# Reordering the end of the attention stage of an attention + mixture-of-experts kernel: products of the residual network, copies and rank products in another order on three engines

## The edit

On PE the first up product of residual batch 0 moves ahead of the values of batch 15, and its second between the turn of batch 14 and the output projection of batch 15. The rank of batch 13 stands behind two blocks of those values instead of one. All up products of batch 1 now come before the rank of batch 14, and the down blocks of batch 0 stand around the turn and the logits of batch 15. On ACT the copies `o_copy` and `xnT_copy` come before the two bias copies, and `res_high` of batch 2 before the last `xnT_copy`. On DVE `res_low` of batch 2 moves ahead of the gate of batch 15. No operation is added or taken out.

```diff
--- before.py
+++ after.py
@@ -542,29 +542,30 @@
                 scores(1, 1, (3,))
                 for i in range(1, NB):
                     step(i, i % 2)
-                values(NB - 1, 1, (0,))
+                pe.wait_ge(prob_ready, J * NB)
+                res_up(pe, 0, 0, 0)
+                values(NB - 1, 1, (0, 1))
                 rank(NB - 3, 1)
-                values(NB - 1, 1, (1, 2, 3))
+                values(NB - 1, 1, (2, 3))
                 turn_xn(NB - 2, 0)
+                res_up(pe, 0, 0, 1)
                 out_proj(NB - 1, 1)
                 logits(NB - 2, 0)
-                pe.wait_ge(prob_ready, J * NB)
+                res_up(pe, 0, 0, 2)
+                res_up(pe, 0, 0, 3)
                 for c in range(IC):
-                    res_up(pe, 0, 0, c)
+                    res_up(pe, 1, 1, c)
                 rank(NB - 2, 0)
-                res_up(pe, 1, 1, 0)
-                res_up(pe, 1, 1, 1)
-                turn_xn(NB - 1, 1)
-                res_up(pe, 1, 1, 2)
-                logits(NB - 1, 1)
-                res_up(pe, 1, 1, 3)
                 pe.wait_ge(res_loaded, 16)
                 pe.wait_ge(prep_w, 3)
                 pe.wait_ge(probT_ready, J * NB)
                 res_down(pe, 0, 0, 0, 0)
+                turn_xn(NB - 1, 1)
+                res_down(pe, 0, 0, 0, 1)
+                logits(NB - 1, 1)
+                res_down(pe, 0, 0, 0, 2)
+                res_down(pe, 0, 0, 0, 3)
                 rank(NB - 1, 1)
-                for j in range(1, J):
-                    res_down(pe, 0, 0, 0, j)
                 for c in range(IC):
                     res_up(pe, 2, 0, c)
                     res_down(pe, 1, 1, 1, c)
@@ -665,15 +666,15 @@
                 normalise(NB - 2, 0)
                 gate_exp(NB - 3, 1)
                 act.wait_ge(bias_loaded, 16)
+                o_copy(NB - 1, 1)
+                xnT_copy(NB - 2, 0)
                 bias_in(act, 0, 0)
                 bias_in(act, 1, 1)
-                o_copy(NB - 1, 1)
-                xnT_copy(NB - 2, 0)
                 for c in range(IC):
                     res_gelu(act, 0, 0, c)
                 normalise(NB - 1, 1)
+                res_high(act, 2, 0)
                 xnT_copy(NB - 1, 1)
-                res_high(act, 2, 0)
                 bias_in(act, 2, 2)
                 for c in range(IC):
                     res_gelu(act, 1, 1, c)
@@ -919,9 +920,9 @@
                 gate(NB - 2, 0)
                 norm_bias(NB - 1, 1)
                 slots(NB - 2, 0)
+                res_low(ve, 2, 0)
                 gate(NB - 1, 1)
                 slots(NB - 1, 1)
-                res_low(ve, 2, 0)
                 coefs_after(NB - 2, 0)
                 coefs_after(NB - 1, 1)
                 ve.wait_ge(slot_step, SS * NB)
```

## What the kernel has to compute

```python
qkv = einsum('bsd,de->bse', x, w_qkv) + b_qkv;  q, k, v = split(qkv, 3)
attn = softmax(q @ k.T / sqrt(128))
x = layernorm(x + (attn @ v) @ w_proj + b_proj)
residual = x.reshape(S, M)
attn_out = layer_norm(residual, attn_nw, attn_nb)
combine, dispatch = top1_gate(attn_out, wg, capacity)     # slot = rank of the token in its expert
dispatched = einsum('sec,sm->ecm', dispatch, attn_out)
h = gelu(einsum('ecm,emi->eci', dispatched, inter_w) + inter_b)
moe_out = einsum('sec,ecm->sm', combine, einsum('eci,eim->ecm', h, output_w) + output_b)
res_mlp_out = gelu(attn_out @ res_inter_w + res_inter_b) @ res_output_w + res_output_b
coef = softmax(attn_out @ res_coef)
x = layernorm(x + res_mlp_out * coef[:, :1] + moe_out * coef[:, 1:] + residual)
```

## The kernel as it stood

| what | value |
|---|---|
| median of 3 runs | 408.49 us (408.38 to 408.94) |
| the profiled execution: its time, its span | 408.79 us, 407.0 us |
| PE busy, share of the span | 391.4 us, 96% |
| DVE / ACT / POOL busy | 329.6 / 310.5 / 281.9 us |
| mean granted PE clock | 0.995 of full |
| PE's share of the chain of waits | 72% |
| PE idle between 175 and 240 us | 3.29 us of 65 |

### Profiler output for the unedited kernel

The page is one execution under the profiler, slowest core; times in us unless marked ns, Lnnn a source line. Parts: engine busy times, 40 slices in busy tenths (PEclk is TensorE's granted clock), DMA queues, the critical chain, the costliest instruction groups (busy, mean ns, idle before and its releaser), DMA issues.

```text
span 407.0 us, 8067 instructions
## 1 busy us (share of the span) xinstructions
PE 391.4 (96%) x2279; PEld 314.0 (77%) x2279; DVE 329.6 (81%) x1157; ACT 310.5 (76%) x641; POOL 281.9 (69%) x292
## 2 busy tenths in 40 slices
PE   8999999999999999988999999999999999999991
PEld 7667777777677777756888888888877899999991
DVE  4858888878888888886439999999996468998994
ACT  4888687888887778878858888888877776877761
POOL 3255787888888878775730666666657739999993
PEclk9999999999999999999999999999999999999998
DMA  7771255552121111400034133343111043334312
GB/s 231 268 268 50 80 183 176 175 172 66 42 66 47 44 35 33 136 5 9 11 95 143 44 108 92 93 119 96 57 40 46 15 129 102 106 105 134 128 52 78
DMA packets 27086, 39.48 MB, mean 97 GB/s; under 512 B 4718, under 2 KB 10861, under 8 KB 27042
## 3 DMA queue, kind: packets, MB, share of 16 engines
q1 hardware_dynamic: 22512, 34.58, 26.6%
q0 software_dynamic: 4096, 4.08, 3.4%
q10 hardware_dynamic: 434, 0.31, 0.3%
HBM read 22.16 MB, written 21.23 MB: 107 GB/s over the span
## 4 chain that ended last, share of the span: by engine, by line
PE 72%; POOL 7%; issue 6%; ACT 6%; DVE 5%; DMA 2%; POOLq 0%; SPq 0%; DVEq 0%; ACTq 0%
PE bank L183 11%; PE bank L433 8%; POOL slots_dram L255 5%; PE bank L1064 4%; PE bank L1056 4%; PE bank L1066 4%; PE bank L1054 4%; PE bank L1055 4%; PE bank L1065 4%; PE bank L473 3%; PE bank L165 3%; PE bank L167 3%; PE bank L166 3%; PE bank L422 3%; ACT rows L602 2%
## 5 line engine op out<-in xcount | busy, mean ns | idle before, releaser
L1180 POOL DMA_INDIRECT moe_dram<-e_out,s_in x64 | 67.9, 1062 | 50.6 <-ACT e_out L1119 34.5
L255 POOL DMA_INDIRECT slots_dram<-rows,slot_all x64 | 63.2, 988 | 27.7 <-issue 15.5
L183 PEld LDWEIGHTS bank<-res_out,h 128*128 128x128 f32 x448 | 57.6, 191 | 4.4
L172 ACT ACTIVATE h<-bank,vecs 128x512 f32<-128x512 f32 x64 | 43.3, 684 | 21.4 <-PE bank L167 21.4
L433 PE MATMUL bank<-probT,x_in 128*128 128x512 f32 x128 | 57.9, 594 | 0.9 <-issue 0.8
L183 PE MATMUL bank<-res_out,h 128*128 128x128 f32 x448 | 58.2, 275 | 0.0
L596 ACT ACTIVATE prob<-bank,nmax 128x512 f32<-128x512 f32 x64 | 43.2, 686 | 18.0 <-DVE nmax L719 18.0
L1108 ACT ACTIVATE h<-bank,vecs 128x512 f32<-128x512 f32 x64 | 43.9, 689 | 10.4 <-PE bank L1056 7.5
L1378 POOL TENSOR_SCALAR res<-y,mean,rs 128x128 f32<-128x128 f32 x56 | 48.1, 869 | 2.4 <-issue 2.0
L1221 DVE TENSOR_TENSOR hL<-h,hH 128x512 fp32r<-128x512 f32 x64 | 45.9, 717 | 2.2
L622 ACT ACTIVATE probT<-bank 128x512 f32<-128x512 f32 x64 | 35.6, 593 | 11.0 <-PE bank L473 10.6
(11 more groups left out here) (187 smaller groups left out, 1024.0 us busy)
## 6 DMA issues: line engine op xcount, KB each, us to landing
slots_dram<-empty_t SPq DMA_DIRECT2D x4, 1056.0 KB, 8.7
s_in<-slots_dram SPq DMA_DIRECT2D x16, 264.0 KB, 2.8
xt_in<-x_T SPq DMA_DIRECT2D x16, 256.0 KB, 3.6
x_in<-x_tok SPq DMA_DIRECT2D x16, 256.0 KB, 2.8
moe_dram<-zero_t SPq DMA_DIRECT2D x4, 1024.0 KB
moe<-moe_dram SPq DMA_DIRECT2D x16, 256.0 KB, 2.8
out<-res SPq DMA_DIRECT2D x14, 256.0 KB, 2.0
wi_in<-inter_w SPq DMA_DIRECT2D x8, 256.0 KB, 3.2
```

What stands on the lines that cost most here:

```text
L172: act.activation(h2[:, u, c], psum[c][:], ACT.Gelu_apprx_tanh, bias=res_bias[:, c:c + 1])\
L183: mm = pe.matmul(R, h2[:, u, c, j * P:(j + 1) * P], res_out[:, c], start=False, stop=(c == IC - 1), skip_group_check=True)
L255: po.indirect_dma_start(out=slots_dram, out_offset=bass.IndirectOffsetOnAxis(ap=slot_all[:, b, j:j + 1], axis=0), in_=rows[:, b, j], in_of ...
L1180: po.indirect_dma_start(out=moe_dram, out_offset=bass.IndirectOffsetOnAxis(ap=s_in[:, t % RING, j, D:D + 1].bitcast(U32), axis=0), in_=e_o ...
```

## Expected

It took the last batch's chain through four scatters and the first expert tile's load as the bound, not PE's work. Gains of 0.46 and 0.1 to 0.2 us made about 0.6 us: 407.9 us, range 407.1 to 409.4.

## Timing with the edit

The kernel now needs 0.58% more time.

The kernel after the change takes 411.64 us (median of 6 runs, 410.81 to 412.56) against 408.72 us before (408.38 to 410.29): ratio 1.0058, 95% interval 1.0042 to 1.0073. It is slower by 0.6%. The ratio is not the quotient of the two medians, which is 1.0071: by the ratio 2.4 us are lost, by the medians 2.9 us. The profiled execution took 410.81 us with a span of 409.0 us, 2.0 us over that of before. A second measurement of three rounds gave 1.0035 (1.0020 to 1.0049), which is 1.4 us.

What follows compares the result with a forecast made beforehand.

Steps and rivals of the forecast that it cites:

- the chain of the last batches: Values of the last batch through slot numbers, scatters and first expert tile load: slots, scatters and tile about 0.6 us earlier.
- the longer wait of TensorE: Before the first expert tile: residual work done 3 us earlier, into a wait of about 3.5 us instead of 0.79.
- the strongest way to a slower kernel: PE's clock falls in the long tile wait; first expert products run at half speed, about 409.8 us; slower had chance 0.20.
- The price: First products of the experts at half speed after a clock fall: about 409.8 us, against the predicted 407.9 us.
- The 409.8 us: Forecast kernel time if PE's clock falls in the tile wait and the first expert products run at half speed.
- The first part: Output projection of batch 15 starts at about 185.05 instead of 185.51 us: 0.46 us gained, carried to the last norm.
- The second part: Turn and logits of batch 15 wait a little less behind the down blocks: 0.1 to 0.2 us more gained.
- The four gelus: On their earlier table load they start earlier and end at about 190.4 us, just in time for batch 14's rank.
- the sum: Total of the chain's gains: slots, scatters and tile about 0.6 us earlier, which the experts, full of PE work, keep.
- the late rank of batch 14: Behind all up products of batch 1: from 191.00 to about 191.15 us, costing nothing while the last slots come later.

Runs made afterwards that it cites:

- The kernel with 2.63 us: The kernel before with TensorE's new order alone, ScalarE and VectorE keeping theirs: 411.72 us, ratio 1.0068 (1.0050 to 1.0086).

## Afterwards

### Why the forecast of no measurable change was wrong

**The main cause.** The change is slower because TensorE's new order gets the residual work done early and leaves the engine idle for 3.3 us, instead of 0.8 us, right before the first expert tile. In nearly every execution its granted clock then falls from 2.4 to 1.2 GHz, and the products behind the wait run at half speed for about 3.4 us. In the profiled execution 24 matmuls there took 4.06 instead of 2.84 us and a turn 1.12 instead of 0.66 us, and the experts started 1.71 us later. Experts and the final stage are full of PE work and never give it back. With half of that wait filled by matmuls whose results nobody reads, the kernel took 408.8 us against 409.09 us before the change, and the loss was gone. One and the same program took 408.64 us in an execution that kept the clock and 410.81 us in one that lost it. The kernel before with nothing changed but three down blocks of residual batch 1 left out, so that its wait grew to 2.83 us, lost the clock as well and took 410.36 us against 409.09 us.

**The step that failed.** The forecast added up a gain of 0.6 us in the chain of the last batches and put the longer wait of TensorE at nothing. The wait itself was foreseen, at about 3.5 us, and measured 3.33 us. So was its effect, but only as the strongest way to a slower kernel, within a chance of 0.20. The one ground given against it was that the clock showed no fall before. In that trace no wait between two matmuls is longer than 0.8 us, so it says nothing about 3.5 us. The runs gave 14 falls in 15 executions of the changed kernel, read from their mean clocks and times. The price was sized well: half speed was put at 1.9 us (409.8 less 407.9 us). With about a quarter of the wait filled by such matmuls the kernel had two groups of run times, with and without a fall, that lie 1.9 us apart. The 409.8 us came out too low all the same, since the gain that they were counted from was smaller, and some executions took more (411.3 to 412.6 us) than any trace explains.

**Where the chain passes.** It was said that TensorE's own work does not bound this stretch, but the chain over the last slots, four scatters and the first expert tile. For the coming of the tile that held. TensorE finished 2.5 us earlier relative to the tile, and the tile came no sooner for it. Within the chain it held less well, as the next step shows.

**The gain of the chain.** The forecast was 0.46 us by an earlier output projection of batch 15, and 0.1 to 0.2 us more because its turn and logits would wait less behind down blocks. The execution profiled after the change runs 0.36 us late ahead of all that moved, and this lag is taken off here. The first part held: the projection starts 0.42 us earlier (185.45 us in the trace, against 185.51 us). The second part failed. The turn starts 0.29 us earlier, the logits 0.34 us, and the rank and the slot numbers only 0.14 us. PE's timeline after:

```profile
191.97 1.14 PE L183 MATMUL bank<-res_out,h 128*128 128x128 f32 x8
192.95 0.60 PE L465 MATMUL bank<-cst,rows 128*128 128x128 f32 x4
...
194.42 1.06 PE L488 MATMUL bank<-vecs,kept_T 128*128 128x10 f32 x8
195.33 2.03 PE L183 MATMUL bank<-res_out,h 128*128 128x128 f32 x16
197.20 0.18 PE L442 MATMUL bank<-msum,upper_b 128*128 128x32 bf16 x1
```

and before:

```profile
192.88 0.66 PE L465 MATMUL bank<-cst,rows 128*128 128x128 f32 x4
...
194.40 1.06 PE L488 MATMUL bank<-vecs,kept_T 128*128 128x10 f32 x8 [0.17 <-ACT kept_T L617]
...
196.08 1.05 PE L183 MATMUL bank<-res_out,h 128*128 128x128 f32 x8
196.98 0.18 PE L442 MATMUL bank<-msum,upper_b 128*128 128x32 bf16 x1
```

At the rank (L442) PE works through two down blocks where before it had one: VectorE has the rank's input at 196.85 us, and the rank starts 0.35 us later, instead of 0.15 us. At the turn (L465) PE is busy with a down block that starts only at 191.97 us, because it stands behind the rank of batch 14. That rank was put at 0.15 us later and came 0.48 us later (191.84 against 191.00 us, less the lag). The four gelus that it was timed by ended as forecast (190.21 us without the lag, against 190.4 us). But the four up products of batch 1, which now stand ahead of it, take PE 0.7 us each. They ran one behind the other from 188.98 to 191.84 us, and the sum took them for done at about 191.15 us.

It was also said that the late rank of batch 14 costs nothing while the last slots come later. By way of the turn it cost a few tenths. In its scatters it cost nothing in the first trace: the first scatter of batch 15 starts 0.94 us behind the start of the last step of its slot numbers, before and after. In the second trace of the same kernel it did. There that step of VectorE took 0.46 us (0.17 us before) and ended together with GpSimd's last scatter of batch 14, and the next scatter came 1.23 us behind the step's start:

```profile
197.78 0.46 DVE L759 TENSOR_SCALAR slot_all<-slo 128x4 uint32<-128x4 f32 x1
```

```profile
197.27 0.97 POOL L255 DMA_INDIRECT slots_dram<-rows,slot_all  x1 [0.30 <-issue]
199.01 0.97 POOL L255 DMA_INDIRECT slots_dram<-rows,slot_all  x1 [0.77 <-DVE slot_all L759]
```

Why the step ran longer is not shown. In all, the tile's turn came 0.28 us earlier in the first trace and 0.10 us in the second, each without its lag, instead of 0.6 us.

The Trainium skill, page TensorE: Matmul & The Clock Gate, section Why this matters for your kernels, advises against idle gaps of TensorE over about 3 us between bursts of matmuls. The traces agree in kind. They differ in that no sharp limit shows: behind waits of 2.63 to 2.83 us the clock fell in 17 of 23 executions of three kernels, and it survived a wait of 3.50 us once.

**What stays open.** Between 0.4 us (by the ratio) and 0.9 us (by the medians) of the first measurement's loss lie beyond the 2.0 us of the profiled execution, in executions that were not profiled. With TensorE's order alone the load of the first expert tile was issued about 1.5 us late, which was not explained either.

### What to carry to other kernels

Filling small waits with work that is off the chain moves idle time, and does not remove it. Add up where it goes: several short waits of TensorE gathered into one of 3 us can lower its clock for what follows, while waits under 1 us, 3.29 us of them in a stretch of 65 us, lowered no clock here. Spread the free work so that some of it is left for the long wait, or fill that wait with idle products as far as the clock needs it, and judge by all runs, since one profile may show either case. When a change has parts on several engines, time them apart: here the copies' new order alone was the better kernel, at 408.52 against 409.27 us.

### What the runs showed of the hardware

Whether the clock falls behind a given wait differs between executions of one program. With the wait before the tile read from one trace of each kernel (two of the changed one), and falls counted by mean clock and time: 0.74 us, 0 of 10 executions; 0.79 us, 0 of 42; 1.67 us, 0 of 10; 2.63 us, 6 of 8; 2.77 us, 6 of 10; 2.83 us, 5 of 5; 3.33 and 3.50 us, 14 of 15. The kernel with 2.63 us has another wait of 1.71 us shortly ahead. A fall cost 1.9 us, and its low stretch lasted 3.4 us in each of the four traces that have one.

The mean clock of an execution is a blunt measure of a fall. One fall of 3.4 us lowers it by 0.004. But the clock also falls behind PE's last matmul, at 403.3 us in the trace of before and at 400.4 us in the second one of after, and this alone spreads the mean from 0.992 to 0.996 in executions without a fall. So a fall is sure where the times part as well.

The granted clock in the views does not tell all at the start of a kernel. The fillers there are the same instruction as those of the filled wait (0.062 us each, 28 in 1.73 us), but 22 of them took 2.53 us at the start, 0.115 us each, while the view gives 1.00 for both (for the start in its window from 0 to 2 us):

```profile
1.04 2.53 PE L406 MATMUL bank<-ones_b 128*128 128x128 bf16 x22 [1.04 <-DVE ones_b L689]
```

The line is of the kernel after. In that trace the first record of the clock begins at 6.8 us, so the 1.00 ahead of it rests on no record. The first fillers look like half speed, and the length of a filled wait has to be taken from matmuls in the middle of the kernel.
